# One attention period on one Trainium2 core: a batch's routing half a period later, K features ahead of Q's, the next batch's transposes at the period's end

## The chip, the cores and the metric

The kernel runs as one program on one core of a Trainium2 chip. The metric is the device time of one execution in microseconds (us); the kernel before takes 815.78 us (median of three runs, 815.73 to 815.97). TensorE is called PE here, VectorE DVE, ScalarE ACT, GpSimd POOL and SyncE SP, as the profile does.

## What is computed

x has 8 batches of 512 tokens with 256 features. The layer adds half a mixture of experts, an attention, and half the same mixture of experts again:

```python
x = x + 0.5 * ffn(layernorm(x))
x = x + attn(layernorm(x))
x = x + 0.5 * ffn(layernorm(x))
# ffn: top-1 gate over 8 experts (softmax(tokens @ wg)), a place per expert by cumulative count,
#      640 places each; relu(t @ w1 + b1) @ w2 + b2, times the gate
# attn, 16 heads of 16, q' = exp(q R - |q|^2 / 2), k' likewise:
kv = einsum('bhnd,bhne->bhde', k_prime, v)
out = einsum('bhnd,bhde,bhn->bhne', q_prime, kv, 1 / (sum(q_prime) + 1e-8))
return out @ Wo.T + bo
```

## The kernel before

Each engine has its own instruction list, written out by hand, and waits on semaphores; nothing reorders a list. There are five stages: normalize and route the tokens for the first experts, the eight experts, the attention with the routing for the second experts folded in, and the eight experts again. The change touches the attention stage alone.

The attention runs in periods r = 0 to 9 (`attend(n, h, r)` on each engine, n = r; periods 3 to 6 are a loop of two bodies). In period r three batches are in work. Batch n is *early*: its normalized tokens are transposed (PE, L895) and split into a 16-bit high half (ACT, L694) and the rest (DVE, L1257); 24 products make Q and K in four pieces (PE, `product`, L759), DVE scales each and adds the bias (L1289), ACT squares it (L708), PE makes the exponents of the feature map from piece and square (L968, L970), ACT takes the exponential (Q to `qf`, L716; K to `kf`, L724), K' is transposed (PE, L982) and copied (ACT, L731), and V is made (PE, then DVE L1304). Batch b = n - 1 is *late*: PE makes kv (L759, written ps<-rows_first), DVE masks it (L1251), PE multiplies it with Q' (called out here, L916), DVE divides (L1268 to L1276, semaphore `s_o`), PE transposes the result (L945), ACT and DVE split it, PE applies Wo, DVE adds the residual (L1317). Then the routing of that batch for the second experts begins: statistics (L1013), POOL's power (L508, L510), shift (L1036), normalized rows (ACT, L608), their transposes (`rows_T`, PE, L778, at the end of the period), the split (`route_evacuate`, `route_low`). In the next period that batch is *placed*: gate logits (`logits`, 32 products of 8 columns), the choice (`route_choose`, `route_seen`), the counts (`counts`, L805 to L809), the places (`route_place`), and POOL scatters its rows (L526).

PSUM has eight banks, and their reuse sets many waits: token transposes, row transposes and Wo's products share banks 0 and 1 (rows of the second routing use 4 and 5 before); kv, out, V and the counts use 2 and 3; Q and K pieces 4 to 7; the logits bank 6; K' transposes 6 and 7. DVE also normalizes the next batch: `norm_stats(n + 1)` (L1225, L1230), POOL's `norm_rstd`, DVE's `norm_shift`, ACT's `norm` (L684). In periods 8 and 9 no batch is early: PE has little to do there, and `keep_warm` products (L766, results unused) stand between.

When POOL has scattered the last batch, SP loads the first expert's rows, and the second experts run to the end.

## Time and profile before

| | |
|---|---|
| median of three runs | 815.78 us |
| the profiled execution | 819.71 us |
| its span, first to last instruction | 818.0 us |
| mean granted TensorE clock | 0.954 |
| PE busy / DVE / ACT / POOL in the span | 89% / 63% / 45% / 33% |
| attention, from kv of period 1 to kv of period 8 | 351.11 to 538.87 us |

The profile is one execution on the chip: per engine the start and length of each instruction, and which event ended the idle time ahead of it. Matmuls overlap, so the length of one is more than it costs: what a group costs is the distance from its first start to the next group's first start. Times are us from the start of the span.

### The profile page before, as it was taken

What the parts mean: (1) busy time and instruction counts of PE and PEld (TensorE: products, weight loads), DVE (VectorE), ACT (ScalarE), POOL (GpSimd) and SP (SyncE); (2) the same over time, 40 slices, a digit from 0 to 9 for tenths busy, and PEclk for the clock granted to TensorE, in tenths of its full rate; (3) what the DMA queues carried; (4) which work ended last, traced back from release to release, by engine and by line L of the source; (5) the groups of instructions that cost most, each with busy time, mean ns of one, the idle gap of its engine ahead of it and who ended that gap; (6) DMA issues with size and microseconds to landing.
All of it is one profiled execution on the core that took longest, in us unless ns stands there. A gap on an engine that the chain in (4) does not pass through costs nothing.

```text
span 818.0 us, 15457 instructions
## 1 busy us (share of the span) xinstructions
PE 727.4 (89%) x5695; PEld 544.5 (67%) x5695; DVE 514.0 (63%) x1174; ACT 368.7 (45%) x591; POOL 272.9 (33%) x245
## 2 busy tenths in 40 slices
PE   2457799999999999999999999987999999999993
PEld 2443588787777876466767676763687787777873
DVE  4890467767766763556668666743667767766751
ACT  3740446634743650433543354332545733744550
POOL 3377223451353343001232123224142352343232
PEclk9558799999999999999999999998999999999997
DMA  9972994342432003601220110101332331433000
GB/s 307 334 256 102 312 342 161 103 158 73 142 108 91 31 14 101 209 1 59 72 79 15 52 51 32 43 24 42 115 114 89 127 131 51 142 109 116 8 1 0
DMA packets 63657, 88.21 MB, mean 108 GB/s; under 512 B 5485, under 2 KB 56049, under 8 KB 63416
## 3 DMA queue, kind: packets, MB, share of 16 engines
q1 hardware_dynamic: 56696, 74.05, 27.6%
q0 software_dynamic: 6912, 13.51, 4.8%
q8 instruction: 31, 0.51, 0.3%
q14 instruction: 18, 0.15, 0.1%
HBM read 59.20 MB, written 38.04 MB: 119 GB/s over the span
## 4 chain that ended last, share of the span: by engine, by line
PE 57%; DVE 18%; issue 9%; POOL 7%; ACT 5%; DMA 3%; SPq 0%; POOLq 0%; DVEq 0%; ACTq 0%
PE ps L851 18%; PE ps L865 17%; PE ps L870 9%; PE ps L759 6%; POOL routed L526 4%; DVE w_lo L1164 3%; DVE xs L1149 2%; DVE r_st L1013 2%; DVE arena L1178 1%; PE ps L970 1%; PE ps L968 1%; ACT rows_first L731 1%; DVE arena L1276 1%; ACT r_xn_both L608 1%; ACT r_xn_both L664 1%
## 5 line engine op out<-in xcount | busy, mean ns | idle before, releaser
L664 ACT ACTIVATE arena<-ps,b_cols 128x640 f16<-128x640 f32 x128 | 101.8, 796 | 198.2 <-PE ps L851 114.9
L1178 DVE TENSOR_TENSOR arena<-r_xn_both,arena 128x640 f16<-128x640 f32 x128 | 123.4, 978 | 68.3 <-ACT r_xn_both L664 68.3
L851 PE MATMUL ps<-xT_hi,w_hi 128*128 128x320 f16 x512 | 111.3, 299 | 0.3 <-DVE xT_lo L1172 0.3
L851 PE MATMUL ps<-xT_hi,w_lo 128*128 128x320 f16 x512 | 111.3, 299 | 0.0
L851 PE MATMUL ps<-xT_lo,w_hi 128*128 128x320 f16 x512 | 111.3, 299 | 0.0
L664 ACT ACTIVATE r_xn_both<-ps,b_cols 128x640 f32<-128x640 f32 x128 | 101.2, 791 | 0.0
L865 PE MATMUL ps<-w_hi,arena 128*128 128x256 f16 x640 | 83.0, 273 | 15.6 <-DVE w_lo L1164 12.9
L551 POOL DMA_INDIRECT out_dram<-y_rows,y_idx x40 | 41.3, 1032 | 152.6 <-DVE y_rows L1193 129.5
L551 POOL DMA_INDIRECT x_rows<-y_rows,y_idx x40 | 41.1, 1028 | 153.1 <-DVE y_rows L1193 130.3
L541 POOL TENSOR_SCALAR w_hi<-w_sb 128x1024 f16<-128x1024 f32 x32 | 88.7, 2800 | 0.3
L1187 DVE SCALAR_TENSOR_TENSOR y_b<-ps,b_sb 128x256 f32<-128x256 f32 x80 | 33.9, 424 | 78.7 <-PE ps L870 78.7
L870 PE MATMUL ps<-w_hi,arena 128*128 128x256 f16 x640 | 82.9, 273 | 0.0
L865 PE MATMUL ps<-w_lo,arena 128*128 128x256 f16 x640 | 82.9, 273 | 0.0
L865 PEld LDWEIGHTS ps<-w_hi,arena 128*128 128x128 f16 x640 | 61.4, 98 | 26.3 <-issue 14.9
L526 POOL DMA_INDIRECT routed<-rows,r_idx x32 | 36.8, 1150 | 122.2 <-DVE r_idx L1104 84.8
L865 PEld LDWEIGHTS ps<-w_lo,arena 128*128 128x128 f16 x640 | 62.6, 98 | 7.2
L870 PEld LDWEIGHTS ps<-w_hi,arena 128*128 128x128 f16 x640 | 62.6, 98 | 7.2
L851 PEld LDWEIGHTS ps<-xT_hi,w_hi 128*128 128x128 f16 x512 | 50.0, 98 | 19.6 <-issue 1.0
L851 PEld LDWEIGHTS ps<-xT_hi,w_lo 128*128 128x128 f16 x512 | 50.1, 98 | 19.5
L851 PEld LDWEIGHTS ps<-xT_lo,w_hi 128*128 128x128 f16 x512 | 50.1, 98 | 19.5
L766 PE MATMUL ps<-wT_hi 128*128 128x512 f16 x190 | 49.5, 424 | 5.4 <-POOLq L523 4.2
L1149 DVE TENSOR_SCALAR xs<-xe 128x256 f32<-128x256 f32 x80 | 29.1, 429 | 30.0 <-DMA xe<-routed 30.0
(157 smaller groups left out, 1253.9 us busy)
## 6 DMA issues: line engine op xcount, KB each, us to landing
w_sb<-in_L_ffn_w_dram SPq DMA_DIRECT2D x32, 1024.0 KB, 6.1
routed<-filler SPq DMA_DIRECT2D x2, 5200.0 KB, 28.9
xe<-routed SPq DMA_DIRECT2D x14, 650.0 KB, 4.2
rows_first<-in_L_attn_x_dram SPq DMA_DIRECT2D x8, 512.0 KB, 8.0
out_dram<-rows SPq DMA_DIRECT2D x8, 512.0 KB, 3.1
x<-x_rows SPq DMA_DIRECT2D x7, 512.0 KB, 4.5
b_sb<-in_L_ffn_b_dram SPq DMA_DIRECT2D x1, 1024.0 KB, 14.1
xe<-routed SPq DMA_DIRECT2D x2, 390.0 KB, 3.6
```

The costliest lines, as they stand in the source:

```text
L526: pool.indirect_dma_start(routed[ph], bass.IndirectOffsetOnAxis(ap=route_idx(r)[:, j:j + 1], axis=0), route_rows(r)[:, j, :], None, bounds ...
L541: nc.gpsimd.tensor_scalar(w2_hi[:, i * FM // 2:(i + 1) * FM // 2, :], w2_sb[r % 2][:, i * FM // 2:(i + 1) * FM // 2, :], W_SCALE, None, AL ...
L551: pool.indirect_dma_start(after_ffn[ph], bass.IndirectOffsetOnAxis(ap=y_idx[r % 2][:, s:s + 1], axis=0), y_rows[r % 2][:, s, :], None, bou ...
L664: nc.scalar.activation(dst.rearrange("p (a t) -> p a t", a=2), ps[:, b:b + 2, 0:HALF], ACT.Relu, scale=H_SCALE / W_SCALE, bias=b1_cols[:, ...
L759: mm = nc.tensor.matmul(dst, stationary, moving, start=(i == 0), stop=(i == len(pairs) - 1))
L766: nc.tensor.matmul(ps[:, bank, :], wT_hi[:, 0, 0, 0:P], wT_hi[:, 0, :, :].rearrange("p k d -> p (k d)"), start=True, stop=True)
L851: mm = nc.tensor.matmul(ps[:, b + a, 0:HALF], w_part[:, k, m * P:(m + 1) * P], x_part[:, k, a * HALF:(a + 1) * HALF], start=(k == 0 and i ...
L865: nc.tensor.matmul(ps[:, b, 0:D], hT_hi[:, m, s * P:(s + 1) * P], w_part[:, m, :], start=(m == 0 and w_part is w2_hi), stop=False)
L870: mm = nc.tensor.matmul(ps[:, b, 0:D], hT_lo[:, m, s * P:(s + 1) * P], w2_hi[:, m, :], start=False, stop=(m == FM - 1))
L1149: nc.vector.tensor_scalar(xs[:, s, :], at[:, s, 0:D], at[:, s, RSTD:RSTD + 1], at[:, s, SHIFT:SHIFT + 1], ALU.mult, ALU.add).then_inc(s_xs, 1)
L1178: nc.vector.tensor_tensor(hT_lo[:, m, :], h_full[:, m % 2, :], hT_hi[:, m, :], ALU.subtract).then_inc(s_hlo, 1)
L1187: nc.vector.scalar_tensor_tensor(out=y_b[:, q, :], in0=ps[:, 4 + q, 0:D], scalar=1.0 / (H_SCALE * W_SCALE), in1=b2_sb[:, bass.ds(n - (r // ...
```

## The change

It reorders the instruction lists of the attention stage; no arithmetic is added or dropped. (1) The row transposes, split, logits, choice, counts and places of the placed batch are done in its placed period alone: `rows_T` moves from the end of the late period to right behind kv of the next one, and the logits between the second and third piece of Q and K. (2) The pieces of Q and K are made in the order K, K, Q, Q (`QK_ORDER`), K's features are exponentiated first, and the wait ahead of the transposes of K' is for those alone. (3) The next batch's tokens are transposed at the end of the period (`tokens_T`), and their split (`tokens_T_high` on ACT, `tokens_T_low` on DVE) moves with it. (4) POOL's `norm_rstd` goes ahead of the scatter, DVE's `norm_shift` ahead of the places. The logits move to unused columns of bank 2 and the counts to bank 3. The diff, cut (constants, then POOL, ACT, PE and DVE):

```diff
-LOGITS, COUNTS = [3, 6], [2, 7]
+LOGITS, COUNTS = [(3, 0), (2, 3 * (P + NH))], [(2, 0), (3, 3 * (P + NH))]
...
 def route_bank(r):
-    return 0 if r < NBAT and r % 2 == 0 else 4
+    return 4 if r < NBAT and r % 2 else 0
+
+def route_psum(where, r):
+    bank, at = where[r // NBAT]
+    return ps[:, bank, at:at + NJ * E]
...
-QK_ORDER = [1, 2, 0, 3]
+QK_ORDER = [2, 3, 1, 0]
...
     def attend(n, h, r):
         hb = h - 1 if r % 2 == 0 else h
+        if r < NBAT - 1:
+            norm_rstd(n + 1, h, r + 1)
         if r >= 2:
             route_scatter(NBAT + n - 2, NBAT // 2 + h - 1, NBAT + r - 2)
-        if r < NBAT - 1:
-            norm_rstd(n + 1, h, r + 1)
         if 1 <= r <= NBAT:
             route_rstd(NBAT + n - 1, NBAT // 2 + hb, NBAT + r - 1)
...
+    def tokens_T_high(n, h, r):
+        act.wait_ge(s_atp, n + 1)
+        if r >= 1:
+            act.wait_ge(s_vps, n)
+        for k in range(KD):
+            nc.scalar.copy(a_xT_hi[:, k, :], ps[:, k, :]).then_inc(s_axhi, 1)
+
+    def square(n, r, i):
+        c = QK_ORDER[i]
+        act.wait_ge(s_qk, 2 * KD * n + i + 1)
+        if i == 0 and r >= 1:
+            act.wait_ge(s_fps, 2 * KD * n)
+        nc.scalar.activation(qk2[:, c, :], qk[:, c, :], ACT.Square).then_inc(s_qk2, 1)
+
     def attend(n, h, r):
         early, late, placed = r < NBAT, 1 <= r <= NBAT, r >= 2
+        hn = h if r % 2 == 0 else h + 1
+        if r == 0:
+            tokens_T_high(0, 0, 0)
+        if placed:
+            route_evacuate(NBAT + n - 2, h, NBAT + r - 2)
         if early:
-            act.wait_ge(s_atp, n + 1)
-            if r >= 1:
-                act.wait_ge(s_vps, n)
-            for k in range(KD):
-                nc.scalar.copy(a_xT_hi[:, k, :], ps[:, k, :]).then_inc(s_axhi, 1)
+            square(n, r, 0)
+            square(n, r, 1)
         if placed:
             route_exp(NBAT + n - 2, h, NBAT + r - 2)
...
         if early:
-            for i, c in enumerate(QK_ORDER):
-                act.wait_ge(s_qk, 2 * KD * n + i + 1)
...
+            square(n, r, 2)
+            square(n, r, 3)
         if r < NBAT - 1:
             norm(n + 1, h, r + 1)
         if early:
-            for c in range(KD):
-                act.wait_ge(s_fps, 2 * KD * n + c + 1)
...
-                nc.scalar.activation(qf[r % 2][:, c, :], ps[:, 4 + c, :], ACT.Exp).then_inc(s_f, 1)
+            for i, c in enumerate(QK_ORDER[:KD]):
...
+                nc.scalar.activation(kf[:, c - KD, :], ps[:, 4 + c, :], ACT.Exp).then_inc(s_f, 1)
         if late:
             route_norm(NBAT + n - 1, h, NBAT + r - 1)
         if early:
-            for c in range(KD):
-                act.wait_ge(s_fps, 2 * KD * n + KD + c + 1)
...
-                nc.scalar.activation(kf[:, c, :], ps[:, 4 + KD + c, :], ACT.Exp).then_inc(s_f, 1)
-        if late:
-            route_evacuate(NBAT + n - 1, h, NBAT + r - 1)
-        if early:
+            for i, c in enumerate(QK_ORDER[KD:]):
+                act.wait_ge(s_fps, 2 * KD * n + KD + i + 1)
+                if i == 0 and r >= 2:
+                    act.wait_ge(s_ops, n - 1)
+                nc.scalar.activation(qf[r % 2][:, c, :], ps[:, 4 + c, :], ACT.Exp).then_inc(s_f, 1)
...
             nc.scalar.copy(kt[r % 2][:, :, :], tok_banks(6)).then_inc(s_kt, 1)
+        if r < NBAT - 1:
+            tokens_T_high(n + 1, hn, r + 1)
...
+    def tokens_T(n, h, r):
+        if r >= 2:
+            pe.wait_ge(s_x2, 2 * (n - 1))
+        for j in range(NJ):
+            pe.wait_ge(s_axn, NJ * n + j + 1)
+            for k in range(KD):
+                mm = nc.tensor.transpose(ps[:, k, j * P:(j + 1) * P],
+                                         a_xn[:, j, k * P:(k + 1) * P], ident[:, :])
+        mm.then_inc(s_atp, 1)
+
+    def project(n, r, i):
+        c = QK_ORDER[i]
+        w, m = c // KD, c % KD
+        product(ps[:, 4 + c, :],
+                [(w_part[:, w, k, m * P:(m + 1) * P], x_part[:, k, :]) for k in range(KD)
+                 for w_part, x_part in ((wT_hi, a_xT_hi), (wT_hi, a_xT_lo), (wT_lo, a_xT_hi))]
+                ).then_inc(s_qkps, 1)
+
...
-        if early:
-            if r >= 2:
-                pe.wait_ge(s_x2, 2 * (n - 1))
-            for j in range(NJ):
-                pe.wait_ge(s_axn, NJ * n + j + 1)
...
         if r == 0:
+            tokens_T(0, 0, 0)
             keep_warm(7, WARM_X1[1])
         if late:
...
         if placed:
-            logits(NBAT + n - 2, h, NBAT + r - 2)
+            if early:
+                pe.wait_ge(s_axlo, KD * (n + 1))
+            else:
+                pe.wait_ge(s_x2, 2 * (n - 1))
+            rows_T(NBAT + n - 2, h, NBAT + r - 2)
         if late:
             pe.wait_ge(s_kv, b + 1)
+            pe.wait_ge(s_f, 2 * KD * (b + 1))
...
+        if early:
+            pe.wait_ge(s_axlo, KD * (n + 1))
+            project(n, r, 0)
+            project(n, r, 1)
+        if late:
+            pe.wait_ge(s_o, b + 1)
+        if placed:
+            logits(NBAT + n - 2, h, NBAT + r - 2)
+        if early:
+            project(n, r, 2)
+            project(n, r, 3)
+        if r == NBAT:
+            keep_warm(5, WARM_TAIL[0])
         if placed:
             counts(NBAT + n - 2, h, NBAT + r - 2)
-        if early:
-            pe.wait_ge(s_axlo, KD * (n + 1))
-            if r >= 1:
-                pe.wait_ge(s_kt, n)
-            for i, c in enumerate(QK_ORDER):
-                w, m = c // KD, c % KD
-                if c == 0 and late:
-                    pe.wait_ge(s_o, b + 1)
-                if c == 2 and placed:
-                    pe.wait_ge(s_rdl, NBAT + n - 1)
...
-                product(ps[:, 4 + c, :],
-                        [(w_part[:, w, k, m * P:(m + 1) * P], x_part[:, k, :]) for k in range(KD)
-                         for w_part, x_part in ((wT_hi, a_xT_hi), (wT_hi, a_xT_lo), (wT_lo, a_xT_hi))]
-                        ).then_inc(s_qkps, 1)
-        if r == NBAT:
-            keep_warm(5, WARM_TAIL[0])
         if late:
-            pe.wait_ge(s_o, b + 1)
...
         if early:
+            if placed:
+                pe.wait_ge(s_rdl, NBAT + n - 1)
+                pe.wait_ge(s_req, NBAT + n - 1)
+                pe.wait_ge(s_rpm, NBAT + n - 1)
...
-            for c in range(2 * KD):
-                if c == 0:
-                    pe.wait_ge(s_qk, 2 * KD * (n + 1))
+            pe.wait_ge(s_qk, 2 * KD * (n + 1))
+            for i, c in enumerate(QK_ORDER):
                 nc.tensor.matmul(ps[:, 4 + c, :], r_heads[:, :], qk[:, c, :], start=True, stop=False)
-                pe.wait_ge(s_qk2, 2 * KD * n + QK_ORDER.index(c) + 1)
+                pe.wait_ge(s_qk2, 2 * KD * n + i + 1)
                 nc.tensor.matmul(ps[:, 4 + c, :], minus_half_head[:, :], qk2[:, c, :],
                                  start=False, stop=True).then_inc(s_fps, 1)
         if r == NBAT:
             keep_warm(7, WARM_TAIL[2])
-        if late:
-            if early:
-                pe.wait_ge(s_f, 2 * KD * n + KD)
-            rows_T(NBAT + b, h, NBAT + rb)
         if early:
-            pe.wait_ge(s_f, 2 * KD * (n + 1))
+            pe.wait_ge(s_f, 2 * KD * n + KD)
...
             mm.then_inc(s_ktps, 1)
+        if r < NBAT - 1:
+            tokens_T(n + 1, hn, r + 1)
...
+    def tokens_T_low(n, h, r):
+        for k in range(KD):
+            dve.wait_ge(s_axhi, KD * n + k + 1)
+            nc.vector.tensor_tensor(a_xT_lo[:, k, :], ps[:, k, :], a_xT_hi[:, k, :],
+                                    ALU.subtract).then_inc(s_axlo, 1)
+
+    def scale_bias(n, r, i):
+        c = QK_ORDER[i]
+        dve.wait_ge(s_qkps, 2 * KD * n + i + 1)
+        if i == 0 and r >= 1:
+            dve.wait_ge(s_fps, 2 * KD * n)
+        nc.vector.tensor_scalar(qk[:, c, :], ps[:, 4 + c, :], QSCALE / W_SCALE, qk_bias[:, c:c + 1],
+                                ALU.mult, ALU.add).then_inc(s_qk, 1)
+
     def attend(n, h, r):
         early, late, placed = r < NBAT, 1 <= r <= NBAT, r >= 2
         b, rb = n - 1, r - 1
         hb = h - 1 if r % 2 == 0 else h
         hn = h if r % 2 == 0 else h + 1
+        if early:
+            tokens_T_low(n, h, r)
         if r < NBAT - 1:
             norm_stats(n + 1, hn, r + 1)
         if late:
...
-        if early:
-            for k in range(KD):
-                dve.wait_ge(s_axhi, KD * n + k + 1)
-                nc.vector.tensor_tensor(a_xT_lo[:, k, :], ps[:, k, :], a_xT_hi[:, k, :],
-                                        ALU.subtract).then_inc(s_axlo, 1)
         if placed:
-            route_choose(NBAT + n - 2, h, NBAT + r - 2)
-            route_seen(NBAT + n - 2, h, NBAT + r - 2)
+            route_low(NBAT + n - 2, h, NBAT + r - 2)
...
             ins.then_inc(s_o, 1)
+        if early:
+            scale_bias(n, r, 0)
+            scale_bias(n, r, 1)
+        if placed:
+            route_choose(NBAT + n - 2, h, NBAT + r - 2)
+            route_seen(NBAT + n - 2, h, NBAT + r - 2)
+        if early:
+            scale_bias(n, r, 2)
+            scale_bias(n, r, 3)
+        if r < NBAT - 1:
+            norm_shift(n + 1, hn, r + 1)
         if placed:
             route_place(NBAT + n - 2, h, NBAT + r - 2)
-        if early:
-            for i, c in enumerate(QK_ORDER):
-                dve.wait_ge(s_qkps, 2 * KD * n + i + 1)
-                if i == 0 and r >= 1:
...
         if late:
             for k in range(KD):
                 dve.wait_ge(s_ohi, KD * b + k + 1)
...
-        if r < NBAT - 1:
-            norm_shift(n + 1, hn, r + 1)
         if late:
...
             route_stats(NBAT + b, NBAT // 2 + hb, NBAT + rb)
             route_shift(NBAT + b, NBAT // 2 + hb, NBAT + rb)
-            route_low(NBAT + b, NBAT // 2 + hb, NBAT + rb)
```

What the lists now look like, at three places (a line number is that of the kernel the list is from, x4 is four such instructions in a row). First DVE, at the passage from period 1 to period 2. `a_st` and `a_mv` are the next batch's statistics, `kv` the masked kv of the late batch. Before:

```order
L1036 SCALAR_TENSOR_TENSOR rows<-r_mv,rows 128x4
L1030 TENSOR_TENSOR r_xT_lo<-ps,r_xT_hi 128x512 x2
L1225 BN_STATS a_st<-x_1 128x6 x4
L1230 BN_AGGR a_mv<-a_st 128x2 x4
L1251 TENSOR_TENSOR kv<-ps,same_head 128x2x128
L1257 TENSOR_TENSOR a_xT_lo<-ps,a_xT_hi 128x512 x2
```

and now:

```order
L1060 SCALAR_TENSOR_TENSOR rows<-r_mv,rows 128x4
L1267 TENSOR_TENSOR a_xT_lo<-ps,a_xT_hi 128x512 x2
L1249 BN_STATS a_st<-x_1 128x6 x4
L1254 BN_AGGR a_mv<-a_st 128x2 x4
L1291 TENSOR_TENSOR kv<-ps,same_head 128x2x128
L1054 TENSOR_TENSOR r_xT_lo<-ps,r_xT_hi 128x512 x2
```

The rest of the tokens (`a_xT_lo`), which stood behind kv, now stands ahead of the statistics and of kv; the routing's rest (`r_xT_lo`) went from ahead of them to behind kv.

Second PE at the same passage, from the last pair of feature products on (`r_xn_both` are rows to route, `a_xn` tokens, `arena` here K'). Before:

```order
L968 MATMUL ps<-w_raw,r_heads 128x512
L970 MATMUL ps<-arena,minus_half_head 128x512
L778 MATMUL ps<-ident,r_xn_both 128x128 x8
L982 MATMUL ps<-ident,arena 128x128 x8
L895 MATMUL ps<-ident,a_xn 128x128 x8
L759 MATMUL ps<-rows_first 128x128 x8
```

and now:

```order
L994 MATMUL ps<-w_raw,r_heads 128x512
L996 MATMUL ps<-arena,minus_half_head 128x512
L1004 MATMUL ps<-ident,arena 128x128 x8
L906 MATMUL ps<-ident,a_xn 128x128 x8
L775 MATMUL ps<-rows_first 128x128 x8
L792 MATMUL ps<-ident,r_xn_both 128x128 x8
L946 MATMUL ps<-kv,rows_first 128x136 x8
```

The row transposes went from ahead of K' to between kv and out.

Third PE in period 8, behind out (L916), up to the warm products that follow the transposes of the late batch's result (`arena`). Before:

```order
L916 MATMUL ps<-kv,rows_first 128x136 x8
L805 MATMUL ps<-r_oh,upto 128x32
L806 MATMUL ps<-r_seen,ones_b 128x32
L809 MATMUL ps<-r_oh,ones_b 128x24
L809 MATMUL ps<-r_oh,ones_b 128x16
L809 MATMUL ps<-r_oh,ones_b 128x8
L766 MATMUL ps<-wT_hi 128x512 x7
L945 MATMUL ps<-ident,arena 128x128 x8
L766 MATMUL ps<-wT_hi 128x512 x8
```

and now, from the last product of the logits on, which now follow out:

```order
L775 MATMUL ps<-wg_lo,r_xT_lo 128x8
L782 MATMUL ps<-wT_hi 128x512 x7
L819 MATMUL ps<-r_oh,upto 128x32
L820 MATMUL ps<-r_seen,ones_b 128x32
L823 MATMUL ps<-r_oh,ones_b 128x24
L823 MATMUL ps<-r_oh,ones_b 128x16
L823 MATMUL ps<-r_oh,ones_b 128x8
L968 MATMUL ps<-ident,arena 128x128 x8
```

Logits, warm products and counts all stand between out and the transposes, and the wait for the divided result (`s_o`) stands ahead of the logits.

## Rows read from the trace of the kernel before

**Rows 1.** Busy time by engine, kv of period 1 to kv of period 8.
```profile
core 0: us, PE busy (x) PEld busy (x) DVE busy (x) ACT busy (x) POOL busy (x), PEclk, DMA share, GB/s
351.11:538.87 187.76, 181.55 (x1279) 125.67 (x1279) 124.89 (x366) 85.89 (x163) 43.60 (x48) 1.00 0.14 45
```

**Rows 2.** Timeline of PE, period 4: start, us, line, operation, idle before it.
```profile
430.95 2.05 PE L759 MATMUL ps<-rows_first 128*128 128x128 f32 x16 [0.23 <-ACT rows_first L731]
432.84 0.17 PE L759 MATMUL ps<-wg_hi,r_xT_hi 128*128 128x8 f16 x1
...
433.65 2.10 PE L916 MATMUL ps<-kv,rows_first 128*128 128x136 f32 x16
...
435.93 0.38 PE L759 MATMUL ps<-a_xT_hi,wT_hi 128*128 128x512 f16 x1
...
454.08 1.41 PE L778 MATMUL ps<-ident,r_xn_both 128*128 128x128 f32 x8
456.02 1.09 PE L982 MATMUL ps<-ident,arena 128*128 128x128 f32 x8 [0.52 <-ACT arena L724]
...
458.22 2.05 PE L759 MATMUL ps<-rows_first 128*128 128x128 f32 x16 [0.23 <-ACT rows_first L731]
```

**Rows 3.** Timeline of ACT at the passage to period 5.
```profile
457.15 1.01 ACT L731 COPY rows_first<-ps 128x1024 f32<-128x1024 f32 x1 [0.23 <-PE ps L982]
458.10 1.07 ACT L694 CAST a_xT_hi<-ps 128x512 f16<-128x512 f32 x2
```

**Rows 4.** Timeline of DVE, period 5.
```profile
457.68 1.39 DVE L1225 BATCH_NORM_STATS2 a_st<-x 128x6 f32<-128x256 f32 x4
459.22 0.38 DVE L1230 BATCH_NORM_AGGREGATE a_mv<-a_st 128x2 f32<-128x6 f32 x4 [0.15 <-DVE a_st L1225]
...
460.74 1.28 DVE L1257 TENSOR_TENSOR a_xT_lo<-ps,a_xT_hi 128x512 f16<-128x512 f32 x2
...
465.69 0.17 DVE L1083 TENSOR_REDUCE r_sum<-r_ex 128x4 f32<-128x32 f32 x1
...
465.99 0.15 DVE L1087 TENSOR_TENSOR r_pm<-r_oh,ps 128x32 f32<-128x32 bf16 x1
```

**Rows 5.** Timeline of PE and DVE, period 1.
```profile
353.20 0.42 DVE L1251 TENSOR_TENSOR kv<-ps,same_head 128x256 f32<-128x256 f32 x1 [6.16 <-PE ps L759]
...
353.68 2.12 PE L916 MATMUL ps<-kv,rows_first 128*128 128x136 f32 x16 [0.52 <-DVE kv L1251]
...
355.64 0.38 PE L759 MATMUL ps<-a_xT_hi,wT_hi 128*128 128x512 f16 x1
...
356.81 1.35 DVE L1276 TENSOR_TENSOR arena<-ps,zr 128x384 f32<-128x384 f32 x3
...
360.82 1.04 PE L945 MATMUL ps<-ident,arena 128*128 128x128 f32 x8
361.03 0.75 DVE L1289 TENSOR_SCALAR w_raw<-ps,qk_bias 128x512 f32<-128x512 f32 x1 [0.55 <-PE ps L759]
...
361.70 0.27 PE L759 MATMUL ps<-wT_hi,a_xT_hi 128*128 128x256 f16 x1
```

**Rows 6.** Timeline of PE, end of period 0.
```profile
348.92 1.09 PE L982 MATMUL ps<-ident,arena 128*128 128x128 f32 x8 [0.69 <-ACT arena L724]
```

**Rows 7.** Timeline of PE and DVE, period 8.
```profile
541.56 2.10 PE L916 MATMUL ps<-kv,rows_first 128*128 128x136 f32 x16
...
542.63 0.19 DVE L1061 TENSOR_TENSOR r_oh<-r_sc,r_best 128x32 bf16<-128x32 f32 x1
...
543.50 0.18 PE L805 MATMUL ps<-r_oh,upto 128*128 128x32 bf16 x1
...
543.63 1.67 PE L766 MATMUL ps<-wT_hi 128*128 128x512 f16 x7
...
546.08 1.09 PE L945 MATMUL ps<-ident,arena 128*128 128x128 f32 x8 [0.78 <-DVE arena L1276]
```

**Rows 8.** Busy time by engine in two stretches of period 9 and after.
```profile
558.61:562.02 3.41, 1.13 (x34) 0.87 (x32) 1.50 (x4) 1.07 (x2) 0.00 (x0) 1.00 0.00 0
562.03:568.85 6.82, 4.85 (x16) 1.86 (x17) 4.12 (x15) 2.12 (x3) 3.12 (x3) 0.50 0.02 3
```

More of the change, by code:

```diff
@@ L770, in rows_T @@
                 b = route_bank(r)
[L771 to L773 removed]
+                if 2 <= r < NBAT:
                     pe.wait_ge(s_rxlo, KD * (n - 1))
@@ L788, in logits @@
                 for j in range(NJ):
-                    mm = product(ps[:, LOGITS[r // NBAT], j * E:(j + 1) * E],
+                    mm = product(route_psum(LOGITS, r)[:, j * E:(j + 1) * E],
                                  [(x[:, k, j * P:(j + 1) * P], w[:, k, :]) for k in range(KD)
@@ L1253, in attend @@
                                             ALU.mult).then_inc(s_kv, 1)
-                if early:
-                    for k in range(KD):
-                        dve.wait_ge(s_axhi, KD * n + k + 1)
-                        nc.vector.tensor_tensor(a_xT_lo[:, k, :], ps[:, k, :], a_xT_hi[:, k, :],
-                                                ALU.subtract).then_inc(s_axlo, 1)
                 if placed:
-                    route_choose(NBAT + n - 2, h, NBAT + r - 2)
-                    route_seen(NBAT + n - 2, h, NBAT + r - 2)
+                    route_low(NBAT + n - 2, h, NBAT + r - 2)
                 if late:
```

29 lines of the change are left out of this document (7 added, 22 removed).

## The prediction

> **What bounds the kernel now.** I read the busy time by engine for the attention first [rows 1]: of 187.76 us between kv of period 1 and kv of period 8, PE is busy for 181.55, DVE for 124.89, ACT for 85.89, POOL for 43.60, all at the full granted clock. Busy shares of PE exaggerate, since matmuls overlap, so I then read the timeline of PE, period 4, from first start to first start [rows 2]. That period lasts 458.22 - 430.95 = 27.27 us. The reader should see in it three places where PE stands still. From the row transposes to those of K' it is 456.02 - 454.08 = 1.94; eight unhindered transposes cost 361.70 - 360.82 = 0.88 [rows 5], so 1.06 is waiting, for normalized rows and for ACT's exponentials. From K' to the next kv it is 2.20, of which two sets of transposes are 1.76: 0.44 of waiting, for the copy of K' on ACT, which starts 0.25 after the transposes end and whose kv follows 1.07 after its start [rows 2, 3]. From out to the first product of Q and K it is 2.28, of which out costs 355.64 - 353.68 = 1.96 [rows 5] and the counts 543.63 - 543.50 = 0.13 [rows 7]: about 0.2 of waiting. So PE has some 27.27 - 1.7 = 25.6 us of work in a full period and 1.7 of waits. PE's list is a single chain: a wait anywhere in it delays everything behind, and the next period too. The question is what the new lists make PE wait for.
>
> **The change, part by part, in a full period (2 to 6).** K is the start of kv.
>
> *Removed.* K' now follows the features directly and its exponentials are long done, and the rows are transposed much later than they are ready: the 1.06 goes. The counts now come late enough behind the choice, so their 0.2 goes too. The 0.44 before kv stays: tokens' transposes stand behind K' as before, and 2.20 - 1.76 is unchanged.
>
> *Added ahead of out.* kv ends at K + 1.89 (432.84 - 430.95) [rows 2], the row transposes at K + 2.77. Out needs the masked kv of DVE. DVE's list now has the tokens' rest first, then the statistics, then kv. The rest can't start before ACT's casts, which begin at K - 0.12 as the copy ends (458.10) and run 1.07 [rows 3]; the rest takes 1.28 and overlaps the second cast, so it ends near K + 1.7. The statistics take 459.22 + 0.38 - 457.68 = 1.92 [rows 4], to K + 3.6 less the small overlap of two DVE instructions. Then comes kv, and PE starts 353.68 - 353.20 = 0.48 after it does [rows 5]: out at K + 4.0, not K + 2.77. That is a wait of 1.25 us. Before, the statistics ran while PE was still transposing (457.68 is ahead of 458.22), and kv waited only for PE. Bounds: 1.0 if instructions overlap more, 1.5 if not at all. Queued behind kv on DVE are the routing's rest and the division; the rest's casts are ready at about K + 4.0 and both fit ahead of out's end.
>
> *Added ahead of V.* Out ends at K + 6.0. Two products of Q and K cost half of 360.82 - 355.64 = 5.18 [rows 5], to K + 8.55; the wait for the divided result ends 356.81 + 1.35 - 353.68 = 4.48 after out's start and a little, at K + 8.55: no wait, but no slack either. Logits 433.65 - 432.84 = 0.81 [rows 2] and two products bring PE to K + 11.95, counts and the result's transposes to K + 12.96. V waits for `r_pm`, which on DVE stands behind the fourth scaling. That starts 0.21 behind its product and runs 0.75 [rows 5], to about K + 12.9; a small shift and sum, reciprocal and `r_pm` take 0.15 and 465.99 + 0.15 - 465.69 = 0.45 [rows 4]. V starts near K + 13.45, a wait of 0.5. Bounds: 0 if DVE overlaps these, 0.8.
>
> So a full period is 25.6 + 1.25 + 0.5 + 0.4 = 27.7 us. Period 7 has no next batch: no statistics, no tokens to transpose (0.88 less), and the copy of K' is uncovered (0.88 more): 25.6 + 0.5 + 0.4 = 26.5 by this. Period 1 has no placed batch: 25.6 - 0.88 - 0.81 - 0.13 = 23.8, out waits from K + 1.89 to K + 4.0, and 0.4 at the end: 26.3. Together 26.3 + 5 x 27.7 + 26.5 = 191.3 against 187.76 [rows 1]: **+3.5 us**.
>
> *Period 0.* K' waits 0.69 for ACT [rows 6] and now needn't; with the part of PE's last matmul that overlaps it is nearer 0.8: **-0.8 us**.
>
> *Periods 8 and 9.* This is the tail in which the last batch passes: result, Wo, statistics, rows, logits, places, scatter, experts. Before, the result's transposes start at 546.08, 7.21 after kv at 538.87 [rows 1, 7]. Now period 8 makes logits, choice and counts of the batch before between the divided result and those transposes. kv's mask has nothing ahead of it on DVE there, out starts at K + 2.77, the result is there at K + 7.3. Logits 0.81; the choice is done 542.63 + 0.19 - 541.56 = 1.26 behind the logits [rows 7]; PE passes the seven warm products in about 1.5 meanwhile (1.67 with the last one's overlap) and then the counts: K + 9.7 to 9.8. That is 2.5 later, and everything behind it (the transposes, Wo, statistics, POOL's power, rows, scatter) hangs in one chain on it. I take **+2.4**, bounds 1.5 and 2.6.
>
> *At nothing.* The same instructions run, no DMA is added. POOL's power for the next batch no longer stands behind the scatter, so DVE's shift isn't held and ACT normalizes earlier; that only shortens a wait which would now end inside PE's work. The scatter of a batch, four DMAs, moves with the places by some 6 us (places from K + 7.5, 465.69 - 458.22, to K + 13); POOL is busy for under a quarter of the time [rows 1], and the last batch's scatter keeps its place in the chain. SP's loads wait for the same semaphores in the same order. In ACT's list the route normalization may hold Q's exponentials, but they are needed only before out.
>
> Sum: 3.5 - 0.8 + 2.4 = **+5 us**. On the profiled execution's span that is 818.0 + 5 = 823; that execution took 819.71, 3.9 above the median of the runs, 815.78. I lay the sum on the median: **820.8 us**.
>
> **A rule that speaks for the change.** [Rows 2] shows PE standing still for 1.06 between row transposes and K' in every full period. The Trainium skill, page Perfetto Trace Analysis, section Optimization Strategy, advises to find the gaps of the bounding engine and to let what they wait for start sooner. By that alone the removed gaps, 1.06 + 0.2 in five periods and part of it in two, would make the time 7 us shorter. The rows speak of the new waits instead, so I don't follow it; it is the second rival.
>
> **The rivals.**
> - *The clock falls in period 8.* PE stands still from the end of out to the divided result, 4.48 - 1.96 = 2.5 us, with no warm products there now; before, they stood there (543.63) [rows 7]. The trace shows a fall: from 558.61 to 562.02 PE was busy for 1.13 of 3.41 at the full clock, and the next 6.82 ran at half, 1.2 of 2.4 GHz [rows 8]. Against it: through all the waits of periods 1 to 7 the clock stayed full [rows 1]. The Trainium skill, page TensorE: Matmul & The Clock Gate, Part 1, says that low activity halves this clock and activity gives it back; the trace agrees. Price: the seven warm products take 3.0 instead of 1.5, all of it on the chain: +1.4, 822.2 us.
> - *Faster: kv isn't held.* If the masked kv were done by the time the row transposes end, out would start at K + 2.77. The point is that DVE's kv must start by K + 2.3, that is the statistics end 1.25 earlier than I count. Then a full period is 26.5, period 1 some 24.9: 24.9 + 6 x 26.5 = 183.9, -3.9; with -0.8 and +2.4 that is -2.3, 813.5 us, and 810.5 if V doesn't wait either. For it: PE's gaps of [rows 2] do go. Against: DVE's list is in order, and the casts can't come earlier.
> - *No change.* The new waits equal the old ones (27.2 a period, a wait at out of 0.8 in all) and the tail costs its lower bound: 0 - 0.8 + 1.5, 816.5 us. The change would then only have exchanged waits.
>
> **How the numbers follow.** A measurement of this kernel tells 0.2%, 1.6 us, from no change. The forecast has 0.55, the fall of the clock 0.22, faster 0.11, no change 0.12. From these: slower by over 0.2% 0.55 + 0.22 + 0.02 = 0.79, within 0.2% 0.10, faster 0.11. The bounds of the two new waits are -0.25 and +0.25 on out (six periods: 1.5), -0.5 and +0.3 on V (six: -3, +1.8) and the tail's -0.9; half of the downward ones together give 818, the fall of the clock with part of the upward ones 823.5. The range is 817.5 to 823.5 us; faster and most of no change are left out.
>
> **What would show it.** In the profile after: no wait ahead of K' but 0.4 ahead of kv as before; in each of periods 2 to 6 a wait of 1.0 to 1.5 ahead of out, released by kv of DVE, which follows the statistics at once; a wait of up to 0.8 ahead of V, released by `r_pm`; periods of 27.7; the result's transposes in period 8 some 9.7 behind kv. The prediction is wrong if out starts with the end of the row transposes, if periods are shorter than 27, or if kv to transposes in period 8 is still near 7.2.

## The result and the profile after

The changed kernel takes 824.05 us (median of five runs, 821.36 to 825.88) beside 815.97 of the kernel before on the same chip (five runs): a ratio of 1.0087, 95% interval 1.007 to 1.0105. On 815.78 that is 822.9 us. It is slower, and the time lies inside the range, 2 us above the forecast of 820.8.

The profiled execution after took 821.36 us, its span is 819.6. Busy time by engine in it, columns as in [rows 1]: kv of period 1 to kv of period 8, and two stretches of period 8.

```profile
344.95:536.87 191.92, 180.31 (x1270) 123.92 (x1271) 125.19 (x372) 86.88 (x161) 39.69 (x50) 1.00 0.14 44
539.63:546.06 6.43, 4.01 (x56) 3.21 (x55) 4.39 (x15) 1.30 (x3) 0.00 (x0) 1.00 0.00 0
546.06:549.47 3.41, 3.41 (x18) 2.30 (x17) 1.55 (x11) 0.60 (x2) 0.57 (x1) 0.50 0.00 0
```

The seven periods take 191.92 us against 187.76 [rows 1], with PE busy 1.2 less. Where that went stands in PE's timeline of period 4, to be laid beside [rows 2]:

```profile
426.82 2.05 PE L775 MATMUL ps<-rows_first 128*128 128x128 f32 x16 [0.23 <-ACT rows_first L745]
428.71 1.09 PE L792 MATMUL ps<-ident,r_xn_both 128*128 128x128 f32 x8
430.78 2.12 PE L946 MATMUL ps<-kv,rows_first 128*128 128x136 f32 x16 [0.99 <-DVE kv L1291]
432.74 0.38 PE L775 MATMUL ps<-a_xT_hi,wT_hi 128*128 128x512 f16 x1
...
435.12 0.38 PE L775 MATMUL ps<-a_xT_hi,wT_lo 128*128 128x512 f16 x1
435.52 0.17 PE L775 MATMUL ps<-wg_hi,r_xT_hi 128*128 128x8 f16 x1
...
439.04 1.07 PE L968 MATMUL ps<-ident,arena 128*128 128x128 f32 x8
440.46 0.27 PE L775 MATMUL ps<-wT_hi,a_xT_hi 128*128 128x256 f16 x1 [0.35 <-DVE r_pm L1111]
...
452.57 1.04 PE L1004 MATMUL ps<-ident,arena 128*128 128x128 f32 x8
453.44 1.04 PE L906 MATMUL ps<-ident,a_xn 128*128 128x128 f32 x8
454.71 1.05 PE L775 MATMUL ps<-rows_first 128*128 128x128 f32 x7 [0.23 <-ACT rows_first L745]
```

The wait ahead of K' is gone, and the one ahead of kv stands as it was. In their place PE now waits for kv's mask ahead of out, which starts 3.96 behind kv, and for `r_pm` ahead of V (1.42 from the result's transposes to V, where 0.88 is work). A third, small delay is new too: the last product of K's pieces starts at 435.12 and costs 0.22, yet the logits start at 435.52. The divided result, for which PE's list has a wait there, doesn't explain it. These lines show the end of the division and the first weight load of the logits (PEld loads PE's weights), in period 2 and in period 4:

```profile
378.27 1.35 DVE L1310 TENSOR_TENSOR arena<-ps,zr 128x384 f32<-128x384 f32 x3
379.68 0.10 PEld L775 LDWEIGHTS ps<-wg_hi,r_xT_hi 128*128 128x128 f16 x1 [0.32 <-DVE arena L1310]
...
433.92 1.35 DVE L1310 TENSOR_TENSOR arena<-ps,zr 128x384 f32<-128x384 f32 x3
435.49 0.10 PEld L775 LDWEIGHTS ps<-wg_hi,r_xT_hi 128*128 128x128 f16 x1 [0.49 <-issue]
```

The result ends 8.45 behind kv in both periods. In period 2 the logits start 0.06 behind it, in period 4 0.25, and there the profile names nothing that was waited for ("issue"). Periods 3 to 6, the loop, have this delay of 0.2 in every trace of the changed lists; periods 2 and 7, which stand outside the loop, don't. Its cause is not shown.

DVE shows why out waits (compare [rows 4]):

```profile
427.29 1.29 DVE L1267 TENSOR_TENSOR a_xT_lo<-ps,a_xT_hi 128x512 f16<-128x512 f32 x2 [5.09 <-ACT a_xT_hi L696]
428.49 1.39 DVE L1249 BATCH_NORM_STATS2 a_st<-x 128x6 f32<-128x256 f32 x4
430.04 0.38 DVE L1254 BATCH_NORM_AGGREGATE a_mv<-a_st 128x2 f32<-128x6 f32 x4 [0.15 <-DVE a_st L1249]
430.34 0.39 DVE L1291 TENSOR_TENSOR kv<-ps,same_head 128x256 f32<-128x256 f32 x1
...
439.11 0.75 DVE L1275 TENSOR_SCALAR w_raw<-ps,qk_bias 128x512 f32<-128x512 f32 x1 [0.39 <-PE ps L775]
...
440.16 0.16 DVE L1111 TENSOR_TENSOR r_pm<-r_oh,ps 128x32 f32<-128x32 bf16 x1
```

DVE is idle for 5.09 us, then the rest of the tokens, the statistics and the mask follow one another without a gap; the statistics could have run in those 5.09. The fourth scaling (439.11) stands ahead of `r_pm` in the same way. Last, PE in period 8, beside [rows 7]:

```profile
539.63 2.02 PE L946 MATMUL ps<-kv,rows_first 128*128 128x136 f32 x16
544.07 0.18 PE L775 MATMUL ps<-wg_hi,r_xT_hi 128*128 128x8 f16 x1 [2.42 <-DVE arena L1310]
...
544.89 2.03 PE L782 MATMUL ps<-wT_hi 128*128 128x512 f16 x7
546.71 0.23 PE L819 MATMUL ps<-r_oh,upto 128*128 128x32 bf16 x1
...
546.89 1.95 PE L968 MATMUL ps<-ident,arena 128*128 128x128 f32 x8
548.63 2.31 PE L782 MATMUL ps<-wT_hi 128*128 128x512 f16 x8
550.84 0.28 PE L775 MATMUL ps<-wT_hi,arena 128*128 128x256 f16 x1
```

With kv of that period at 536.87, the result's transposes start at K + 10.02 (K + 7.21 before) and Wo's products at K + 13.97. Behind the wait of 2.42 the granted clock was 0.50 for 3.41 us (the third row of the first fence): eight transposes, 1.04 at full clock, take 1.95. So the rival of the falling clock came true here, together with the forecast's waits.

Three sums: the periods +4.16; period 0 -0.89 (from the first product of K or Q to kv of period 1, 16.82 after and 17.71 before, in a stretch where both clocks are full); the tail 13.97 against 10.30 at Wo's products, +3.67. Together +6.9 us, against +7.1 by the ratio.

### The profile page after: what moved, and what is told of

It is laid out like the page before. It is cut to its first block, busy times and chain, and to the rows that moved or that the text cites. A ratio compares the mean times of both kernels' runs of the same rounds, so it can differ in the third digit from the quotient of the medians.

```text
span 819.6 us, 15453 instructions
## 1 busy us (share of the span) xinstructions
PE 724.7 (88%) x5695; PEld 542.8 (66%) x5695; DVE 511.0 (62%) x1174; ACT 371.4 (45%) x591; POOL 267.5 (33%) x245
## 4 chain that ended last, share of the span: by engine, by line
PE 67%; DVE 15%; issue 7%; POOL 3%; ACT 3%; DMA 2%; SPq 0%; POOLq 0%; DVEq 0%; ACTq 0%
PE ps L879 17%; PE ps L865 17%; PE ps L775 12%; PE ps L884 9%; PE ps L994 3%; PE ps L996 3%; DVE w_lo L1188 3%; DVE xs L1173 2%; POOL routed L530 2%; PE ps L946 2%; DVE arena L1202 1%; DVE a_st L1249 1%; DVE r_st L1037 1%; ACT r_xn_both L668 1%; PE ps L1004 1%
## 5 line engine op out<-in xcount | busy, mean ns | idle before, releaser
L1202 DVE TENSOR_TENSOR arena<-r_xn_both,arena 128x640 f16<-128x640 f32 x128 | 120.4, 954 | 69.2 <-ACT r_xn_both L668 69.2
L530 POOL DMA_INDIRECT routed<-rows,r_idx x32 | 31.8, 993 | 102.7 <-DVE r_idx L1128 74.9
L782 PE MATMUL ps<-wT_hi 128*128 128x512 f16 x190 | 47.6, 411 | 5.4 <-POOLq L527 4.2
```

Of the source, the lines that this page charges most:

```text
L530: pool.indirect_dma_start(routed[ph], bass.IndirectOffsetOnAxis(ap=route_idx(r)[:, j:j + 1], axis=0), route_rows(r)[:, j, :], None, bounds ...
L782: nc.tensor.matmul(ps[:, bank, :], wT_hi[:, 0, 0, 0:P], wT_hi[:, 0, :, :].rearrange("p k d -> p (k d)"), start=True, stop=True)
L1202: nc.vector.tensor_tensor(hT_lo[:, m, :], h_full[:, m % 2, :], hT_hi[:, m, :], ALU.subtract).then_inc(s_hlo, 1)
```

## The experiments

A table first, each kernel by one trace and by its ratio to the kernel before, timed on the same chip. The times K + are starts counted from kv of that period; the rows are those that PE transposes last, for the last batch.

| kernel | kv of period 1 to kv of 8 | period 4 | out in it, K+ | Wo's products, period 8, K+ | last rows, K+ | ratio (95%) |
|---|---|---|---|---|---|---|
| before | 187.76 | 27.27 | 2.70 | 10.30 | 18.08 | 1 |
| changed | 191.92 | 27.89 | 3.96 | 13.97 | 21.75 | 1.0087 (1.007–1.0105) |
| changed, again | 193.57 | 27.88 | 3.96 | 13.91 | 21.70 | 1.0075 (1.0058–1.0092) |
| statistics first | 184.15 | 26.63 | 2.82 | 14.35 | 22.12 | 0.9976 (0.9965–0.9987) |
| places before scaling | 188.94 | 27.38 | 3.97 | 14.35 | 22.14 | 1.0036 (1.0021–1.005) |
| result first in period 8 | 191.92 | 27.88 | 3.97 | 10.30 | 19.48 | 1.0065 (1.005–1.0081) |
| and the scatter last | 191.91 | 27.87 | 3.96 | 10.29 | 18.04 | 1.0048 (1.0035–1.0062) |
| warm products in the wait | 193.60 | 27.88 | 3.96 | 13.77 | 21.54 | 1.0086 (1.0067–1.0104) |
| warm products on both sides | 191.90 | 27.87 | 3.96 | 12.72 | 20.51 | 1.0055 (1.0036–1.0075) |
| before, mask held | 195.98 | 28.10 | 3.96 | 10.30 | 18.10 | 1.0097 (1.0078–1.0117) |
| all four repairs | 181.17 | 26.12 | 2.82 | 10.30 | 18.04 | 0.9909 (0.9894–0.9923) |

**The changed kernel again**, no edit.

> The changed kernel itself, unchanged, as the yardstick on the same chip for the experiments beside it, and as a second trace of it. If its time spreads because the clock is granted differently in the attention's head and in period 8, then wherever this trace shows the full clock through the wait of period 8, the distance from kv of period 8 to Wo's products is about 1.2 to 1.4 shorter than 13.97 us; the periods 2 to 6 are 27.7 to 28.0 us in any case. About +7 us over the kernel before.

Periods 2 to 6 are 27.70 to 27.95, as in the first trace. But period 1 took 27.90 instead of 26.22. Two rows, PE's out in period 1 and the busy time from 350.40 on:

```profile
349.54 2.74 PE L946 MATMUL ps<-kv,rows_first 128*128 128x136 f32 x14 [1.91 <-DVE kv L1291]
```
```profile
350.40:353.70 3.30, 3.30 (x14) 2.51 (x14) 0.90 (x4) 0.00 (x0) 0.15 (x1) 0.50 0.02 5
```

Behind the new wait of 1.91 ahead of out, the clock fell to its half: 1.68 us, a cost of the change that the forecast has no term for. In the first trace the same wait was followed by the full clock. In period 8 the clock fell again and Wo's products were not earlier (K + 13.91).

**Statistics first.** On DVE, undoing one part of the change:

```diff
-                if early:
-                    tokens_T_low(n, h, r)
                 if r < NBAT - 1:
                     norm_stats(n + 1, hn, r + 1)
+                if early:
+                    tokens_T_low(n, h, r)
```

> The changed kernel, with DVE's statistics of the next batch ahead of the rest of the tokens again, as they stood before; nothing else. Main theory (out waits for the masked kv, which stands behind rest and statistics): the mask starts near K + 2.1, out at K + 2.77 where the row transposes end, periods 2 to 6 are 26.5 to 26.8, period 1 some 24.9 to 25.1, and the time is 7 to 8 us below the changed kernel, so within 1 us of the kernel before. Rival (out waits for something else that comes as late, Q's exponentials or the copy of K'): out stays at K + 4.0 and the time where it is. Rival (the rest of the tokens comes too late for the first product instead): out at K + 2.77, but a wait of up to 1 us ahead of K's first piece, and half the gain or less.

PE and DVE in period 4 of it:

```profile
424.15 2.05 PE L775 MATMUL ps<-rows_first 128*128 128x128 f32 x16 [0.23 <-ACT rows_first L745]
426.04 1.09 PE L792 MATMUL ps<-ident,r_xn_both 128*128 128x128 f32 x8
426.97 2.02 PE L946 MATMUL ps<-kv,rows_first 128*128 128x136 f32 x16
```
```profile
424.62 1.29 DVE L1267 TENSOR_TENSOR a_xT_lo<-ps,a_xT_hi 128x512 f16<-128x512 f32 x2 [1.24 <-ACT a_xT_hi L696]
426.24 0.42 DVE L1291 TENSOR_TENSOR kv<-ps,same_head 128x256 f32<-128x256 f32 x1 [0.33 <-PE ps L775]
```

The mask starts at K + 2.09, now released by PE; out follows the row transposes without a wait; the seven periods take 184.15, 7.77 less, and the time falls from 1.0075 to 0.9976 of the kernel before. No rival fits: out does not wait for Q's features or the copy, and K's first piece has no wait. The wait ahead of out is the mask's place on DVE, and it decides whether the whole change is a clear loss. How much is left without it is less certain: the ratio says 2.0 us faster than before, while the distances in this trace add to 0.5 (periods -3.6, period 0 -0.9, Wo's products in period 8 +4.05).

**Places before scaling.** On DVE, `r_pm` ahead of the fourth scaling and the shift:

```diff
                 if early:
                     scale_bias(n, r, 2)
+                if placed:
+                    route_place(NBAT + n - 2, h, NBAT + r - 2)
+                if early:
                     scale_bias(n, r, 3)
                 if r < NBAT - 1:
                     norm_shift(n + 1, hn, r + 1)
-                if placed:
-                    route_place(NBAT + n - 2, h, NBAT + r - 2)
```

> The changed kernel, with DVE's places (r_pm) ahead of the fourth scaling and of the next batch's shift; nothing else. Main theory (V waits 0.5 us for r_pm because it stands behind those two): the wait ahead of V goes in periods 2 to 7, each is 0.4 to 0.55 shorter, 2.5 to 3.3 us in all. Rival (the wait is taken up again by the exponents, which need the fourth scaling and its square): V starts 0.5 earlier but the exponents wait, and the time stays within 1 us. Rival (r_pm would then wait for the counts themselves and holds the scaling): V waits as before and the time is the same or 1 to 2 us longer.

Each of periods 2 to 6 is 0.51 shorter, period 7 0.44, 2.98 in all; by the ratios 0.0039, 3.2 us. PE's waits from period 3 to kv of period 8, by what it waited for (total, times, longest), no longer list `r_pm`:

```profile
PE ps L946 <- DVE kv L1291: 4.1, 4, 1.1
PE ps L775 <- ACT rows_first L745: 1.1, 5, 0.2
```

**Result first in period 8.** PE's and DVE's lists for that period alone:

```diff
+                if r == NBAT:
+                    logits(NBAT + n - 2, h, NBAT + r - 2)
+                    keep_warm(5, WARM_TAIL[0])
                 if late:
                     pe.wait_ge(s_o, b + 1)
-                if placed:
+                if placed and r != NBAT:
                     logits(NBAT + n - 2, h, NBAT + r - 2)
...
-                if r == NBAT:
-                    keep_warm(5, WARM_TAIL[0])
-                if placed:
+                if placed and r != NBAT:
                     counts(NBAT + n - 2, h, NBAT + r - 2)
...
+                    counts(NBAT + n - 2, h, NBAT + r - 2)
```

The first `+` block stands ahead of the wait for the divided result, the last behind the result's transposes and their eight warm products; the places follow the split of the result on DVE, and the logits of that batch lie in bank 6.

> The changed kernel, with period 8 alone put in another order: logits of the placed batch (in another bank) and the seven warm products stand in the wait for the divided result, then the result's transposes, and counts and places behind them; periods 1 to 7 as they are. Main theory (logits, choice and counts on PE's list hold the result's transposes, and all behind them is one chain): the transposes start at K + 7.3 instead of 10.0, Wo's products near K + 10.4 instead of 13.97, rows near K + 18.2, the clock stays full through the wait, and the time is 2.5 to 3.7 us below the changed kernel. Rival (the chain behind is held elsewhere, by the scatter of the batch before or by POOL): transposes at K + 7.3, but the last rows as late as they were, and less than 1 us gained.

The transposes start at K + 7.25 and Wo's products at K + 10.30, and the clock stays full. But the last rows come at K + 19.48, only 2.27 earlier. PE at Wo and at the rows, and POOL:

```profile
548.85 0.28 PE L777 MATMUL ps<-wT_hi,arena 128*128 128x256 f16 x1 [0.17 <-DVE arena L1336]
...
558.03 1.22 PE L794 MATMUL ps<-ident,r_xn_both 128*128 128x128 f32 x5 [2.50 <-ACT r_xn_both L614]
```
```profile
554.72 0.97 POOL L532 DMA_INDIRECT routed<-rows,r_idx  x1 [0.30 <-issue]
555.70 0.22 POOL L514 TENSOR_TENSOR r_mv<-r_mv,eps 128x4 f32<-128x4 f32 x1
```

The chain met the scatter's four DMAs on POOL, so the rival was partly right. The time, 1.0065 beside 1.0075 with overlapping intervals, doesn't tell 2.3 us from nothing here; the trace does.

**And the scatter last.** On POOL, on top of it:

```diff
-                if r >= 2:
+                if r >= 2 and r != NBAT:
                     route_scatter(NBAT + n - 2, NBAT // 2 + h - 1, NBAT + r - 2)
                 if 1 <= r <= NBAT:
                     route_rstd(NBAT + n - 1, NBAT // 2 + hb, NBAT + r - 1)
+                if r == NBAT:
+                    route_scatter(NBAT + n - 2, NBAT // 2 + h - 1, NBAT + r - 2)
```

> The third experiment (result first in period 8) and on top of it POOL's scatter of the placed batch behind the power for the last batch's statistics, in period 8 alone. In the third experiment the transposes started at K + 7.25 and Wo's products at K + 10.30, but the last rows' transposes only at K + 19.48, where K + 18.08 would follow from the kernel before: POOL was in the scatter's four DMAs until 1.45 us after the statistics were ready. Theory (the scatter holds the power): rows at K + 18.0 to 18.2, 1.4 less than in the third experiment, 3.6 less than in the changed kernel. Rival (the scatter, later now, holds POOL for the last batch instead): rows at K + 18.1, but the first expert's rows as late as in the third experiment.

The last rows come at K + 18.04, as in the kernel before, and the first expert's transposes 18.85 behind them, where the result-first kernel had 18.97: nothing came back. The ratio is 1.0048; the next kernel, run on the same chip, whose last rows come at K + 21.54, has 1.0086. The difference is 3.1 us.

**Warm products in the wait.** The seven products of period 8 moved from behind the logits to ahead of the wait for the divided result:

```diff
+                if r == NBAT:
+                    keep_warm(5, WARM_TAIL[0])
                 if late:
                     pe.wait_ge(s_o, b + 1)
...
-                if r == NBAT:
-                    keep_warm(5, WARM_TAIL[0])
```

> The changed kernel, with the seven warm products of period 8 moved ahead of the wait for the divided result; nothing else. In four traces of lists with an idle PE in that wait the granted clock was 0.50 for some 3.4 us right behind it, and in the one trace with products in it (the result-first order) it stayed full. If the idle wait brings the clock down: full clock through period 8, the seven products hidden in the wait, logits at K + 7.2 as now, the result's transposes near K + 9.3 to 9.6 (choice and counts still ahead of them) instead of 10.0 to 10.9, Wo's products near K + 12.6 instead of 13.9 to 14.35, and the time 1.2 to 1.7 below the changed kernel. If the clock falls whatever stands there: 0.50 again, Wo's products at K + 13.5 or later, no gain.

A miss: the clock fell all the same, only later. Busy time before the fall and in it:

```profile
542.82:549.40 6.58, 4.49 (x57) 3.30 (x56) 4.50 (x16) 1.30 (x3) 0.00 (x0) 1.00 0.00 0
549.60:552.80 3.20, 3.20 (x16) 2.23 (x13) 1.78 (x11) 1.07 (x2) 0.99 (x1) 0.50 0.00 0
```

PE now stood still for 0.91 ahead of the logits and 1.19 behind them, waiting for the choice. The transposes began at K + 9.48 but ran at half clock, and Wo's products came at K + 13.77.

**Warm products on both sides.** Ten more in that wait, the seven left behind the logits, and eight in period 1 ahead of out:

```diff
+                if r == 1:
+                    keep_warm(7, 8)
                 if late:
                     pe.wait_ge(s_kv, b + 1)
...
+                if r == NBAT:
+                    keep_warm(5, 10)
                 if late:
                     pe.wait_ge(s_o, b + 1)
```

> The changed kernel, with ten warm products more in period 8, ahead of the wait for the divided result (the seven behind the logits stay), and eight in period 1, in the wait ahead of out; both only where PE stands idle. The last experiment on this moved the seven products into the wait and the clock fell all the same, only later, at K + 9.4, with idle time of 0.91 and 1.19 on either side of the logits. If it is the emptiness of the whole stretch from out to the result's transposes that brings the clock down: with 17 products there the granted clock stays full in period 8, the result's transposes start near K + 9.7 and Wo's products near K + 12.75 instead of 13.8 to 14.35; and in period 1, where the clock fell in two of six traces of this order of the lists (27.9 instead of 26.2), it stays full. Time 1.2 to 2 below the changed kernel. If something else sets it: 0.50 in period 8 again, Wo's products at K + 13.8 or later, no gain.

Busy time in period 8 from the end of the row transposes to those of the result, then in period 1; and the first product of Wo:

```profile
541.39:548.28 6.89, 6.63 (x72) 4.34 (x71) 4.78 (x18) 1.30 (x3) 0.00 (x0) 1.00 0.00 0
346.73:372.96 26.23, 25.81 (x153) 17.04 (x153) 15.21 (x39) 11.68 (x22) 2.42 (x4) 1.00 0.13 41
```
```profile
551.35 0.28 PE L775 MATMUL ps<-wT_hi,arena 128*128 128x256 f16 x1 [0.27 <-DVE arena L1336]
```

The clock is full in both places. The result's transposes start at K + 9.65 and Wo's products at K + 12.72: the tail without the fall costs 12.72 - 10.30 = 2.42, and the fall some 1.2 more (1.6 where it lay worse, 14.35). The ratio, 1.0055, has an interval that overlaps that of the changed kernel, so this gain is read from the trace alone. For period 1 one trace proves little, as the clock was full there in four of six traces with the same wait and no products.

**Before, mask held.** The suspected cost put into the kernel before, on DVE alone:

```diff
+                if early:
+                    for k in range(KD):
+                        dve.wait_ge(s_axhi, KD * n + k + 1)
+                        nc.vector.tensor_tensor(a_xT_lo[:, k, :], ps[:, k, :], a_xT_hi[:, k, :],
+                                                ALU.subtract).then_inc(s_axlo, 1)
                 if r < NBAT - 1:
                     norm_stats(n + 1, hn, r + 1)
```

and the same five lines taken away behind kv's mask.

> The kernel before, with one edit: in DVE's list the rest of the tokens and the statistics of the next batch stand ahead of kv's mask, as in the changed kernel; PE's list and all else as before. It prices the suspected wait by itself. Main theory (kv's mask behind rest and statistics holds out): out starts at K + 3.9 or later instead of K + 2.7 in periods 2 to 6, and each is some 1.2 us longer, 6 us in all, about as much as the first experiment took out of the changed kernel (7.8). As the rest of the tokens waits here for transposes that PE makes just ahead of kv, and not earlier, out may come later still, up to K + 5, and the loss up to 12 us. Rival (the wait is a product of the new place of the row transposes, not of DVE's order): out at K + 2.7 and the time of the kernel before.

DVE's mask and PE's out in period 4:

```profile
436.68 0.39 DVE L1256 TENSOR_TENSOR kv<-ps,same_head 128x256 f32<-128x256 f32 x1
```
```profile
437.12 1.54 PE L916 MATMUL ps<-kv,rows_first 128*128 128x136 f32 x11 [1.12 <-DVE kv L1256]
```

With kv at 433.16, out starts at K + 3.96, the value of the changed kernel, in PE's old order. The periods grow by 8.22 in all and the time by 0.97%, 7.9 us. That is more than 6, and again by the clock: period 1 took 28.88 and period 5 28.98, each with 0.50 granted behind the wait ahead of out, while its neighbours 3, 4 and 6 took 28.08 to 28.20. These three grew by 0.7 to 1.1 and not by the whole 1.26 of out, as part of what follows was waiting before: in period 4 the row transposes to K' take 1.69 here and took 1.94. The rival (the new place of the row transposes) falls.

**All four repairs** on the changed kernel: statistics first, places before scaling, result first in period 8, and the scatter last there.

> The changed kernel with all four repairs: statistics ahead of the rest of the tokens, places ahead of the fourth scaling, result first in period 8, and POOL's scatter behind the power there. If the costs are separate terms that add: periods 2 to 6 of 26.1 to 26.2 us, period 7 of 25.9, period 1 of 24.85, sum 181.3 to 181.5 from kv of period 1 to kv of period 8 (187.76 before, 191.92 changed), rows in period 9 at K + 18.1; so some 6.3 + 0.9 = 7 us below the kernel before, about 14 below the changed one. If they hide one another (the wait at V replaced by one at the exponents): periods of 26.6 and 3 to 4 us below the kernel before.

Busy time from kv of period 1 to kv of period 8, and PE's waits from period 3 on:

```profile
345.12:526.29 181.17, 178.04 (x1271) 123.99 (x1271) 124.44 (x364) 86.88 (x161) 42.27 (x48) 1.00 0.14 47
```
```profile
PE ps L779 <- ACT rows_first L749: 2.2, 6, 1.1
```

The terms add: 191.92 - 7.77 - 2.98 = 181.17, which is what was measured. Of PE's waits this view lists only that for the copy of K'. The kernel takes 808.76 us beside 815.85 (ratio 0.9909): faster than both.

**Before again**, no edit, one run.

> The kernel before, unchanged, for a second trace. Its first profiled execution took 819.71 us where its timed ones had a median of 815.78; its granted clock was 0.50 for 3.4 us in the attention's head, which cost about 1.45 there. Expected: from kv of period 1 to kv of period 8 again 187.7 to 187.8, Wo's products of period 8 at K + 10.3 and rows at K + 18.1; the head 21.6 from the first transposes to kv of period 1 instead of 23.1 if the clock stays full there; whatever else differs lies ahead of the attention.

```profile
348.98:536.71 187.73, 181.50 (x1279) 125.68 (x1279) 124.94 (x366) 85.84 (x163) 43.54 (x48) 1.00 0.14 45
327.60:331.00 3.40, 3.40 (x10) 1.24 (x9) 1.29 (x2) 1.07 (x2) 0.86 (x1) 0.50 1.05 374
```

The periods repeat to 0.03 us. The clock fell in the attention's head again, and the head took 23.10 as before; where it did not fall, in the kernel with the mask held, the head took 21.64. Both traces of the changed kernel have the full clock there (20.7), one of its variants has the fall (22.18). So such a fall may come with either order. What shifts the start of the attention between 324.2 and 328.0 from trace to trace, ahead of all that was changed, I haven't traced. It is part of why single times of one kernel lie up to 4 us apart.

## Why the prediction was right or wrong

- **Removed waits: right.** The 1.06 ahead of K' and the wait of the counts are gone, the 0.4 ahead of kv stayed. With nothing put in their place, all four repairs show what the removal is worth: 187.76 - 181.17 = 6.6 us of the 7 that were worked out from the gaps of [rows 2]. The Trainium skill, page Perfetto Trace Analysis, section Optimization Strategy, advises to find the bounding engine's gaps and to let what they wait for start sooner; the traces agree that this pays, but only once the waits that took the gaps' place were gone too.
- **Out's wait: right in place, cause and size.** Forecast K + 4.0 and 1.25; measured K + 3.96 to 4.04, and 26.63 instead of 27.88 in period 4 when the statistics go first. The rival "kv isn't held" had put the threshold at a mask by K + 2.3 and the time at 813.5 us; the kernel in which the mask starts at K + 2.09 has a ratio of 0.9976, 813.8. Its periods bear the rival's sum out (184.15 us for 183.9); that the time agrees as well is partly luck, since the tail in it came 4.05 later and not the 2.4 of that sum.
- **V's wait: right.** Forecast 0.5; its removal gave 0.51.
- **Logits, a miss of the term "no wait, but no slack either".** The divided result came in time, at K + 8.45 for a forecast of K + 8.55, but in periods 3 to 6 the logits start 0.2 later than it allows, so periods are 27.9 instead of 27.7. The term put this at nothing; the runs don't show what it is. Most of it stays with all four repairs, where period 2 takes 25.89 and periods 3 to 6 take 26.12 to 26.16. Period 2, with 27.71, is as forecast, periods 1 and 7 with 26.22 and 26.33 nearly (26.3, 26.5). In sum +4.16 for a forecast of +3.5.
- **Period 0: right**, -0.89 for -0.8.
- **The tail: the forecast's case failed.** The term +2.4 supposed the full clock in period 8; with the clock held full it measures 2.42. But the clock fell in all five traces with the logits behind the wait and no added products (both of the changed kernel, the two DVE edits, the seven products moved), and the tail costs +3.67. The step that failed is the chance of 0.22: I argued from the waits of periods 1 to 7, through which the clock had stayed full [rows 1], but none of those is near 2.42, and they lie between stretches of full work, not ahead of logits and of a second wait. The rival's time, 822.2, is the nearest of those forecast to 822.9, but its price of 1.4 came out near for another reason than it gave. It charged 1.5 to the seven products; with products on both sides these take 1.51, and in the changed kernel 1.82, as the clock fell only when most had run. The eight transposes behind them took 1.74 instead of 0.91, and that is most of the 1.25.
- **The clock in period 1: not in the sum.** The wait ahead of out in period 1 is 1.91, and in two of six traces with it unfilled the clock fell there, at 1.68 us each.
- **A wait that adds nothing to the sum:** the scatter, costed at nothing, is indeed nothing in the changed order; it became the next holder only when the tail was shortened (1.4 us).

## What to carry to other kernels

When a step is moved earlier in one engine's list, look at what it now stands ahead of on that list: the rest of the tokens, which waits for late casts, was put ahead of statistics that were ready, and these two ahead of a small mask that the bounding engine needs at once. Work that is ready belongs into the idle time ahead of an instruction that waits, and a short instruction with a waiting reader goes ahead of long ones without. A change that moves many things may hold a gain and a larger loss, which experiments on its parts take apart: here undoing one line's place turned +0.8% into -0.2%, and four small edits into -0.9%.

## What was not expected of the hardware

The clock fell from 2.4 to 1.2 GHz behind waits much shorter than the stretch of slow clock that followed. In period 8 it was granted at 0.50 for 3.41 us behind a wait of 2.42 and the logits; in period 1 for at least 3.3 behind a wait of 1.91, but not in every trace; and with the mask held in the kernel before, in period 5, behind a wait of only 1.16:

```profile
466.30:469.20 2.90, 2.90 (x17) 2.35 (x17) 1.00 (x6) 0.00 (x0) 0.00 (x0) 0.50 0.00 0
```

Waits of the same size in the periods beside it had no fall. The Trainium skill, page TensorE: Matmul & The Clock Gate, Part 1, says that the clock is lowered after little activity and given back by activity, and that the same kernel meets this differently from run to run. The traces agree with the last two: in period 8 the granted clock was 1.00 again behind the 3.41 us at 0.50, in which PE was busy throughout, and period 1 differs from trace to trace. Little activity, though, isn't what stood ahead of the fall in period 8: PE was busy for 4.01 of the 6.43 us before it. Why the same lists kept the full clock in one execution and lost it in another is not shown by these runs. Seven products moved into one wait didn't hold the clock while the waits around the logits stood open; products in both did, in the one trace of it.
